# Fourteen zero products in two waits of TensorE of a decoder layer

**Trace summary.** How to read it: one execution, slowest core, us unless ns; L and a number is a source line. 1 busy time by engine, 2 the same in 40 slices (tenths; PEclk the granted TensorE clock), 3 DMA queues, 4 the chain that set the end, 5 groups by cost and what they waited for, 6 DMA issues and landing times.

```text
span 65.6 us, 1437 instructions; the slowest of 8 cores (63.4 to 65.6 us)
## 1 busy us (share of the span) xinstructions
PE 58.5 (89%) x450; PEld 48.6 (74%) x450; DVE 49.1 (75%) x197; ACT 34.9 (53%) x83; POOL 29.1 (44%) x45
## 2 busy tenths in 40 slices
PE   0998999999999999999999995799958999999950
PEld 0664779789899779789977892798827888799820
DVE  2303485889637999658999989959999787799960
ACT  0704454947697875169409407306246494589720
POOL 4800499930890049979999167423333011000000
PEclk9999999999999999999999999757999999999999
DMA  0489899979310000000000000000000000000022
GB/s 0 121 183 249 190 285 247 193 225 291 135 40 0 0 5 0 10 0 0 0 0 0 0 0 10 0 0 0 0 0 0 5 0 0 0 0 0 10 80 80
DMA packets 3937, 3.87 MB, mean 59 GB/s; under 512 B 471, under 2 KB 3032, under 8 KB 3930
## 3 DMA queue, kind: packets, MB, share of 16 engines
q1 hardware_dynamic: 3642, 3.26, 18.8%
q10 hardware_dynamic: 288, 0.52, 3.2%
HBM read 3.52 MB, written 0.26 MB: 58 GB/s over the span
## 4 chain that ended last, share of the span: by engine, by line
PE 74%; DVE 10%; DMA 7%; issue 2%; ACT 2%; DVEq 0%
PE po L1250 11%; DMA xin<-x 7%; PE po L1125 7%; PE st_bank L1212 5%; PE ox L1286 4%; PE ox L1266 3%; PE pm L1286 3%; PE work L1349 2%; PE work L1344 2%; PE work L1343 2%; PE st_bank L1232 2%; DVE x L692 2%; ACT hqt L474 2%; PE st_bank L1349 2%; PE ox L1283 2%
## 5 line engine op out<-in xcount | busy, mean ns | idle before, releaser
L1028 POOL TENSOR_TENSOR rstd<-mv,half_pow 128x1 f32<-128x1 f32 x12 | 6.6, 553 | 12.5 <-DVE mv L743 6.0
L1125 PE MATMUL po<-zeros 128*128 128x256 bf16 x54 | 10.1, 351 | 2.0 <-DVE ones_f L555 1.7
L1125 PEld LDWEIGHTS po<-zeros 128*128 128x128 bf16 x54 | 6.6, 126 | 4.3 <-issue 2.4
L1250 PE MATMUL po<-v,probs 128*128 128x65 f32 x64 | 8.6, 277 | 0.1
L1250 PEld LDWEIGHTS po<-v,probs 128*128 128x128 f32 x64 | 7.7, 191 | 0.8 <-ACT probs L408 0.3
L641 DVE TRANSPOSE_TENSOR_REDUCE rmax<-st_bank 128x16 f32<-128x512 f32 x8 | 5.5, 700 | 1.7 <-PE st_bank L1212 1.6
L408 ACT ACTIVATE probs<-st_bank 128x512 f32<-128x512 f32 x8 | 4.7, 597 | 2.7 <-PE st_bank L1232 2.7
L1066 POOL TENSOR_TENSOR wf<-w_m,conv_sb 128x512 f32<-128x512 f32 x3 | 3.9, 1327 | 4.2 <-DVE w_m L624 4.2
L413 ACT ACTIVATE ot<-ox 128x256 f32<-128x256 f32 x5 | 1.9, 384 | 6.9 <-PE ox L1266 6.9
L1212 PE MATMUL st_bank<-qt,kt 64*128 64x128 f32 x64 | 4.6, 285 | 0.0
L1266 PE MATMUL ox<-ident,o_sb 128*128 128x128 f32 x16 | 3.3, 289 | 1.3 <-DVE o_sb L662 1.2
(11 more groups left out here) (230 smaller groups left out, 171.1 us busy)
## 6 DMA issues: line engine op xcount, KB each, us to landing
conv_sb<-conv SPq DMA_DIRECT2D x1, 768.0 KB, 10.2
wqk_raw<-wqk ACTq DMA_DIRECT2D x2, 256.0 KB, 4.9
xin<-x SPq DMA_DIRECT2D x2, 128.0 KB, 5.6
wv_raw<-wv SPq DMA_DIRECT2D x1, 256.0 KB, 5.6
w_raw<-w1t SPq DMA_DIRECT2D x1, 256.0 KB, 5.7
w_raw<-w2t SPq DMA_DIRECT2D x1, 256.0 KB, 6.2
ctxt_sb<-ctxt SPq DMA_DIRECT2D x1, 256.0 KB, 6.6
wout_sb<-wout SPq DMA_DIRECT2D x1, 256.0 KB, 9.4
```

The costliest lines, as they stand in the source:

```text
L1028: nc.gpsimd.tensor_tensor(rstd[:, i, b:b + 1], mv[:, i, b, 1:2], half_pow[:, 0:1], ALU.pow)\
L1125: mm(po[:, 0:2 * P], zeros[:, 0:P], zeros[:, :], start=True, stop=True)
L1250: ins = mm(po[:, h * DE:(h + 1) * DE], probs[k][:, h * S:(h + 1) * S], v[:, b, HU * s + h, :], start=True, stop=True)
```

**Timings so far.**

- time, 3 runs: 68.42 us median (67.09 to 71.02)
- the profiled execution: 67.48 us, the span of its slowest core (core 2) 65.6 us
- spans of cores 0 to 7: 64.9, 64.7, 65.6, 63.4, 63.8, 63.7, 64.1, 64.8 us
- mean granted TensorE clock of cores 0 to 7: 0.974, 1.000, 0.974, 1.000, 1.000, 1.000, 1.000, 0.972
- busy on core 2: TensorE 89%, VectorE 75%, ScalarE 53%, GpSimd 44%
- chain that ended last: TensorE 74%, VectorE 10%, DMA 7%

**Computes.**

```
x: 32 x 128 x 128, ctx the same, all float32
x = x + attention(layernorm(x))     8 heads of 64, softmax; out projection, layernorm
                                    with gamma and beta; (y + its input) / sqrt(2)
x = x + cross(layernorm(x), ctx)    q = (elu(x)+1)^5, k = (elu(ctx)+1)^5,
                                    scores = (q k^T) * decay; out = scores ctx / row sums
x = x + ffn(layernorm(x))           inputs quantized to 8 bits by row, weights to -1, 0, 1;
                                    up to 512, convolution of 3 taps, silu, down to 128
```

**Modification.** A second helper, which writes zero products to `pm` in place of `po`, is called with nine between the values product of the first cross attention and the transposes of the last output. The existing helper is called with five between the transpose of the last normalized sequence and the first up product.

```
+            def keep_clock_pm(n):
+
+                for _ in range(n):
+                    mm(pm[:, 0:2 * P], zeros[:, 0:P], zeros[:, :], start=True, stop=True)
...
             transpose_xh2(1)
             eps_c(3)
             ctx_values(0)
+            keep_clock_pm(9)
             transpose_o(7)
             project_out(3, 0)
             project_out(3, 1)
...
             ctx_values(2)
             transpose_xq(0)
             transpose_xh2(3)
+            keep_clock(5)
             up_hi(0, 0)
             ctx_scores(3)
             transpose_xq(1)
```

**After the run.** The kernel now needs 1.4% less time.

| | before | changed |
|---|---|---|
| time, median | 67.46 us (66.94 to 72.22, 22 runs) | 66.81 us (66.18 to 71.57, 22 runs) |
| ratio | | 0.9864, 95% interval 0.9828 to 0.9899 |
| the profiled execution | 67.48 us | 67.13 us |
| its slowest core | core 2, 65.6 us | core 2, 65.6 us |
| mean clock, cores 0 to 7 | three at 0.972 to 0.974, five at 1.000 | 1.000, 0.996, 1.000, 0.998, then four at 1.000 |

The changed kernel is faster by 1.4%, 0.9 us. In the executions above 70 us (4 of the 22 before, 8 of the 22 changed) two or more cores run at 0.81 of full clock for most of their span: these count in the medians of the table and in no comparison, and the ratios with an interval also leave out those that are more than 1.5% above the fastest of their kernel, or in which one die is over 1% longer than the other.

What follows compares the result with a forecast made beforehand. The prediction took one dependent chain through TensorE and VectorE to bound the stretch from 40 to 49.5 us. Free zero products and a kept clock worth 0.8 us gave 67.48 - 0.8 = 66.7 us, between 65.9 and 68.0.

Steps and rivals of the forecast that it cites:

- the zero products are free: In both TensorE waits: nine take 0.98 us of 1.24 us, five 0.55 us of 0.80 us, adding nothing at full clock.
- the gain is the clock kept on the cores that lost it: From first wait on: cores 0, 2 and 7 fall to half clock for some 3.5 us; keeping it brings the gain.
- The size of one fall: Last output's transposes to first up product: 8.0 us on core 2, 7.2 us on full-clock core 4, so 0.8 us.
- The time: Whole kernel: 67.48 - 0.8 = 66.7 us, a gain of 1.2%, between 65.9 and 68.0 us.
- within 2%: Whole kernel: the changed time lies within 2% of the time before; chance 0.62.
- executions of the kernel before lose the clock in the second wait too: Wait ahead of the first up product: earlier executions losing the clock there would gain more, over 2%; chance 0.30.
- The way to the other side: Clock falls before the first wait; products at 0.195 us overrun the waits by 0.5 and 0.2 us: 68.4 us.

**Why the prediction was right, and where a term was off.**

The main cause: on some cores of each execution TensorE's granted clock fell from 2.4 to 1.2 GHz about the end of a 1.24 us wait for the last attention output, and stayed there for 3.4 us. The nine zero products fill that wait, and the fall is gone. Without them 9 of 32 traced cores lost the clock there; with nine or eighteen of them 0 of 50 did (the eight cores of an execution each, less those at 0.81 of the clock). It costs a core 1.06 to 1.22 us: 8.01 to 8.17 us from the last output's transposes to the first up product against 6.95 us, with the same instructions, also between cores of one execution.

All executions on record say the same by the mean clock of each core (0.970 to 0.975 where it was lost for 3.4 us, 0.995 or more where it wasn't; cores at 0.81 are not counted):

| zero products in the two waits | executions | cores counted | of these lost the clock |
|---|---|---|---|
| none, the kernel before (run again beside each set of the others) | 64 | 428 | 133 |
| five in the second | 20 | 140 | 47 |
| nine in the first | 19 | 130 | 1 |
| nine and five, the changed kernel | 39 | 244 | 2 |
| eighteen and five | 4 | 24 | 0 |
| nine in the first, four fewer ahead of the second | 6 | 32 | 8 |

And it reaches the time: in 23 of 32 executions under 70 us of the kernel before, the slowest core had lost the clock, in the changed kernel in 1 of 14.

- **That the zero products are free** was right. Nine were put at 0.98 us inside 1.24 us, and the wait shrank by 0.98 us; five at 0.55 us inside 0.80 us, and it shrank by 0.54 us. With eighteen in place of nine the transposes came 0.56 us late and all eight cores lost 0.47 us to the end.
- **That the gain is the clock kept on the cores that lost it** was right, and not a matter of the added instructions: cores that kept the clock took 6.95 us both before and after.
- **The size of one fall** was the term that was off: 0.8 us in the prediction, 1.06 us measured on its core 2. The prediction took the full-clock core's up product to start at about 48.0 us, from a table of whole microseconds in which the slice from 48 to 49 us was fully busy. The timeline has it at 47.73 us, in the slice before. The kernel as a whole gained about 0.0136 x 67.46 = 0.92 us by the ratio, and 1.07 us between the medians under 70 us. It need not gain all of a fall, since the slowest core is another one when the fall is gone: in the profiled execution of before, core 1 took 64.7 us at full clock beside core 2's 65.6 us.
- **The time**, 66.7 us, came out at 66.81 us, and "within 2%" was right at 1.4%. That it came so close is partly luck, twice. The prediction scaled from one execution, 67.48 us, which happened to lie at the median. And the median of 66.81 us counts 8 executions above 70 us against 4 before; under 70 us the changed kernel's median is 66.34 us, so the fall that was put too small was made up for by more of these executions.
- **That executions of the kernel before lose the clock in the second wait too** was named as the way to a gain over 2%. No traced core shows it, in 16 of the kernel before and 16 with five alone. It was seen in a kernel with the nine, without the five and without four zero products of the kernel before that stand shortly ahead of the second wait: on three of eight cores, at 1.5 us each, since the up products behind it start 0.43 us apart in place of 0.23. With the four in place, losses are rare with or without the five: 1 of 130 cores with the nine alone, 2 of 244 with both. So the nine carry the gain in the clock and nothing on record shows that the five add to it; with the five alone 47 of 140 cores lost the clock, as often as before, and the time was 1.0004 (0.9888 to 1.0120) of it.
- **What is left open** is a second source of slow executions. With the nine alone three of eight executions took 67.97 to 68.08 us, and with both groups 3 of 14 took 67.13 to 69.15 us. In four of these six no core had lost the clock. In the one of them that was traced (67.13 us, changed kernel) x landed late on the slowest core, whose first transposes came at 9.06 us. The others were not traced, so this cause is likely for them and not shown.
- **The way to the other side**, zero products at half clock that overrun their waits, did not come about: no core was at half clock when it reached them. Two of its figures were off. A zero product wholly at half clock takes 0.215 us (four of them from 43.73 to 44.59 us on a core of another execution of the kernel before), not 0.195 us. And 67.48 + 0.5 + 0.2 is 68.2 us, so 0.2 us of the 68.4 us come from no row.

The Trainium skill, "TensorE: Matmul & The Clock Gate", section "Part 1: The HAM clock gate", says that the gate has two states and that the activity it watches is counted in a window that runs freely and isn't restarted by a kernel. The traces agree with the first for these falls: the granted clock was full or 0.50, beside the 0.81 at which some cores ran in other executions. The second would fit what they leave unexplained, that one and the same 1.24 us wait loses the clock on two to four of eight cores of most executions and on none of another; no run here measures it.

**What to carry to other kernels.**

A wait of about a microsecond on TensorE can cost twice: once as the wait, and once as half clock for the 3.4 us behind it. It does so only on some cores, while the time is that of the slowest core. So look at the granted clock of every core, and compare a core that fell with one that didn't in the same execution.

Don't judge a filler by one execution: five products in the second wait, which do nothing for the gain, gave 66.52 us with full clock on all cores the first time. The mean clock of every core in every execution told more than the times here. It set 1 of 130 cores against 133 of 428, where the times of the nine alone went from 66.25 to 68.08 us.

Fill such a wait with as many products of zeros as fit from start to start, on a bank that nobody reads. A fall costs more ahead of a part that TensorE bounds (1.5 us against 1.06 us here), but look first whether the clock falls there at all: ahead of the up products the four zero products that already stood there held it, and five more changed nothing that was measured.

**What the runs showed of the hardware.**

- A fall began between 0.13 us before and 0.53 us behind the start of the first product after the 1.24 us wait, on nine traced cores, and lasted 3.4 us although TensorE was busy from that product on.
- A wait of 0.80 us, with waits of 0.38 and 0.21 us within the two microseconds ahead of it, went with a fall on three of eight cores, which began up to 0.9 us behind the start of the first up product. With four more zero products ahead of it, and so without the wait of 0.38 us, none of 16 traced cores fell there.
- At full clock a zero product of 256 columns in bf16 takes 0.109 us in a row, on either bank alike, and at half clock 0.215 us. VectorE and ScalarE were not slowed by them: from the transposes to the first up product it is 6.95 us with and without the five inside that stretch.
- The traced cores reach their first transposes 6.6 to 9.1 us into their span, as x lands, those of one execution up to 2.2 us apart (6.87 to 9.06 us in the changed kernel); this moves the slowest core by about as much as the whole change does.
